# 19 more unread products in the prologue, and the steps of the second image and the first chunk placed anew

**Profile.** One profiled execution on the slowest core, in us unless ns is written; L12 is line 12 of the kernel. 1 busy time (PEld: TensorE's weight loads), 2 busy tenths in 40 slices (PEclk: granted clock), 3 DMA queues, 4 the chain that ended last, 5 costly groups with the idle time before them and its releaser, 6 DMA issues.

```text
span 596.0 us, 4935 instructions; the slowest of 8 cores (588.9 to 596.0 us)
## 1 busy us (share of the span) xinstructions
PE 392.2 (66%) x1378; PEld 137.9 (23%) x1378; DVE 510.4 (86%) x425; ACT 308.2 (52%) x380; POOL 388.5 (65%) x235
## 2 busy tenths in 40 slices
PE   7989785788385637873583479269776683445483
PEld 7844221254121102220120012022221120010020
DVE  3668588777979997969789999999999999999973
ACT  4223897854465337783564338535734673243412
POOL 0000376586999796868747676867996897686631
PEclk9689987859698757995596579669887985556597
DMA  6101118948213580057426831693048235910201
GB/s 196 72 1 71 42 49 159 203 122 238 81 35 91 177 196 20 15 147 205 147 109 179 232 120 52 216 223 113 35 146 224 95 111 171 268 48 16 98 0 70
DMA packets 23155, 71.40 MB, mean 120 GB/s; under 512 B 3156, under 2 KB 3668, under 8 KB 22616
## 3 DMA queue, kind: packets, MB, share of 16 engines
q1 hardware_dynamic: 22400, 69.48, 41.2%
q10 hardware_dynamic: 728, 1.61, 0.9%
HBM read 53.26 MB, written 12.06 MB: 110 GB/s over the span
## 4 chain that ended last, share of the span: by engine, by line
DVE 62%; PE 14%; DMA 6%; ACT 5%; issue 5%; POOL 4%; SPq 3%; DVEq 0%; ACTq 0%; POOLq 0%
DVE state L1366 35%; DVE banks L1347 19%; DMA xt<-in_x 3%; PE banks L1531 3%; POOL state L734 3%; DVE state L1361 2%; DMA dtq<-dt_scratch 2%; PE banks L1640 2%; DMA xs<-xn 1%; PE banks L1686 1%; DVE banks L1345 1%; PE banks L1714 1%; PE banks L1627 1%; SPq L518 1%; ACT decays L1058 1%
## 5 line engine op out<-in xcount | busy, mean ns | idle before, releaser
L734 POOL TENSOR_TENSOR state<-state,cg 128x1024 f32<-128x1024 f32 x127 | 298.7, 2355 | 95.5 <-DVE state L1366 78.2
L1366 DVE TENSOR_TENSOR_SCAN state<-decays,banks 128x1024 f32<-128x1024 f32 x112 | 256.0, 2285 | 5.2 <-ACT decays L1058 1.5
L1058 ACT ACTIVATE decays<-dtq,a_neg 128x1024 f32<-128x1024 f32 x112 | 126.6, 1146 | 146.2 <-DMA dtq<-dt_scratch 73.0
L1347 DVE TENSOR_TENSOR banks<-banks,uq 128x1024 f32<-128x1024 f32 x112 | 137.9, 1232 | 22.4 <-PE banks L1733 15.7
L1733 PE MATMUL banks<-bcs,late_w 32*128 32x512 f32 x112 | 45.2, 893 | 108.2 <-DVE banks L1347 106.7
L1766 PE MATMUL banks<-state,late_w 128*32 128x512 f32 x448 | 76.1, 762 | 17.4 <-POOL state L734 17.2
L1531 PE MATMUL banks<-xs,wtap 128*128 128x512 f32 x64 | 38.5, 754 | 17.8 <-DMA xs<-xn 13.5
L1733 PEld LDWEIGHTS banks<-bcs,late_w 32*128 32x128 f32 x112 | 11.2, 244 | 135.1 <-DVE banks L1347 130.0
L1345 DVE TENSOR_TENSOR banks<-banks,uq 128x1024 f32<-128x1024 f32 x16 | 19.7, 1232 | 12.0 <-PE banks L1728 10.7
L1766 PEld LDWEIGHTS banks<-state,late_w 128*32 128x32 f32 x448 | 10.0, 120 | 79.0 <-POOL state L734 57.8
L1531 PEld LDWEIGHTS banks<-xs,wtap 128*128 128x128 f32 x64 | 15.0, 247 | 41.4 <-issue 25.3
(11 more groups left out here) (244 smaller groups left out, 577.0 us busy)
## 6 DMA issues: line engine op xcount, KB each, us to landing
dtq<-dt_scratch SPq DMA_DIRECT2D x28, 512.0 KB, 5.7
uq<-u_scratch SPq DMA_DIRECT2D x28, 512.0 KB, 6.7
cg<-c_scratch SPq DMA_DIRECT2D x28, 512.0 KB, 5.7
xs<-xn SPq DMA_DIRECT2D x14, 256.0 KB, 5.3
x_scratch<-xt SPq DMA_DIRECT2D x2, 1024.0 KB, 5.6
cg<-c_halves_scratch SPq DMA_DIRECT2D x4, 512.0 KB, 8.2
xn<-x_scratch SPq DMA_DIRECT2D x2, 1024.0 KB, 6.8
dt_scratch<-dt SPq DMA_DIRECT2D x7, 256.0 KB, 5.3
```

Source lines behind the costliest of these rows:

```text
L734: pool.tensor_tensor(v, v, cg[:, k % C_SLOTS, :], ALU.mult).then_inc(gated, 1)
L1058: act.activation(decays[:, n % DECAYS, :], dtq[:, g % NQ, :], ACT.Exp, scale=a_neg[:, g:g + 1]).then_inc(decayed, 1)
L1347: dve.tensor_tensor(product, bp, uq[:, g % NQ, :], ALU.mult).then_inc(bx_done, 1)
L1366: dve.tensor_tensor_scan(state[:, n % STATES, :], decays[:, n % DECAYS, :], product, 0.0, ALU.mult, ALU.add).then_inc(scanned, 1)
```

**Timings so far.**

| what | before |
|---|---|
| time, median of 3 runs | 599.13 us (597.94 to 599.23) |
| time of the profiled execution | 597.78 us |
| its span on the slowest core, number 3 | 596.0 us |
| spans of the 8 cores | 588.9 to 596.0 us |
| busy: VectorE, TensorE, GpSimd, ScalarE | 510.4, 392.2, 388.5, 308.2 us |
| 112 scans of 1024 pixels, each | 2285 ns |
| 112 products ahead of them, each | 1232 ns |
| first product of the first chunk starts at | 71.49 us |
| load of the second image: issued, landed | 104.88, 117.66 us |

**Task.**

```python
x = x + words_step(group_norm(x))     # _L0_conv_ref
x = x + mamba_step(group_norm(x))     # _L1_conv_ref

def _L0_conv_ref(x, negative_dict):
    f_norm = x / jnp.linalg.norm(x, axis=1, keepdims=True)
    d_norm = negative_dict / jnp.linalg.norm(negative_dict, axis=1, keepdims=True)
    dist = (1.0 - jnp.einsum('bchw,nc->bnhw', f_norm, d_norm)) * 0.5
    index = jnp.argmin(dist, axis=1)
    replace = (jnp.min(dist, axis=1, keepdims=True) < 0.625)
    return x * (1.0 - replace) + negative_dict[index].transpose(0, 3, 1, 2) * replace

# _L1_conv_ref: layer norm over the channels, four chunks of 64 channels, for each chunk:
    xi, z = jnp.split(einsum('bld,ed->ble', x, in_proj_w), 2, axis=-1)
    xc = silu(causal_depthwise_conv4(xi) + conv_b)
    dt, Bs, Cs = split(einsum('bld,ed->ble', xc, x_proj_w))
    dt = softplus(dt @ dt_proj_w.T + dt_proj_b)
    h = exp(dt * A) * h + (dt * xc) * Bs          # scan over 1024 pixels, 128 x 16 states
    y = (h * Cs).sum() + xc * D_param
    y = (y * silu(z)) @ out_proj_w.T + skip_scale * x
# then a second layer norm, proj_w, proj_b
```

**Change tried.** The second group of unread products in the prologue grows from 10 to 23, and 6 more stand between the products that spread the indices and those that fetch the words: 19 in all. The step `first_xn0` (first half of the channels of the normed first image, on ScalarE) moves from half-step 2 of the first chunk to a place in the prologue. Many steps of the plans are at other half-steps or in another order; what each computes is the same. Because the new group takes a turn of the PSUM banks, the prologue's later steps use other banks.

```diff
@@ -61,45 +61,46 @@
 POOL_SEQ = {4: ["post_gate0", "post_gate1"], 15: ["prep_u"]}
 SP_SEQ = {3: ["group_load2"], 14: ["prep_bc_store"], 19: ["group_load3"], 20: ["prep_store"],
           21: ["prep_load0", "prep_load1", "prep_load2", "prep_c_load0", "prep_load3", "prep_c_load1"]}
-PE_BATCH = {(0, 18): ["w_sum"], (0, 22): ["c_mean0", "a_norm0", "a_norm1"], (0, 23): ["a_sim00"],
-            (0, 24): ["a_sim01"], (0, 25): ["a_sim10"], (0, 26): ["a_sim11"], (0, 28): ["a_sim20"], (0, 29): ["a_sim21"],
-            (0, 30): ["c_mean1", "a_sim30"], (0, 31): ["c_square0", "a_sim31"], (1, 3): ["a_index0"],
-            (1, 17): ["a_index1"], (1, 18): ["a_word00"], (1, 19): ["c_square1", "a_word01"], (1, 20): ["c_proj01"],
-            (1, 22): ["c_proj00"], (1, 23): ["a_word10"], (1, 24): ["a_word11"], (1, 25): ["c_proj11"],
-            (2, 0): ["c_proj10"], (2, 3): ["a_group1"], (2, 15): ["a_cen0"], (2, 17): ["a_cen1"],
-            (2, 19): ["a_square0"], (2, 20): ["a_square1"]}
-ACT_BATCH = {(0, 18): ["w_sum"], (0, 19): ["a_affine00"], (0, 20): ["a_affine01"], (0, 21): ["c_sq0"],
-             (0, 22): ["a_rn"], (0, 25): ["c_sq1", "a_near0"], (0, 28): ["a_near1"], (0, 29): ["c_msq0"],
-             (0, 30): ["a_near2"], (1, 0): ["c_msq1", "a_near3"], (1, 1): ["c_rs0"], (1, 5): ["a_index0"],
-             (1, 14): ["a_index1"], (1, 18): ["c_rs1"], (1, 20): ["c_keep01"], (1, 22): ["c_keep00"],
-             (2, 0): ["c_keep10", "c_keep11", "a_sum10"], (2, 1): ["a_sum11"], (2, 7): ["a_rstd1"],
-             (2, 10): ["a_affine10", "a_affine11"], (2, 12): ["a_keep0"], (2, 13): ["a_csq0"],
-             (2, 15): ["a_keep1"], (2, 16): ["a_csq1"], (2, 18): ["a_rs0"], (2, 20): ["a_rs1"], (2, 24): ["a_xn0"],
-             (2, 27): ["a_xn1"]}
-DVE_BATCH = {(0, 27): ["a_pick0"], (0, 31): ["a_pick1"], (1, 0): ["a_code0"], (1, 1): ["a_pick2"], (1, 3): ["a_code1"],
-             (1, 4): ["a_pick3"], (1, 7): ["a_code2"], (1, 9): ["a_code3"], (1, 20): ["a_mix00"],
-             (1, 22): ["a_mix01"], (1, 25): ["a_mix10"], (1, 27): ["a_mix11"], (2, 6): ["a_gm1"]}
-POOL_BATCH = {(0, 15): ["a_newton0"], (0, 25): ["w_less"], (0, 28): ["a_same0"], (0, 31): ["a_same1"],
-              (1, 1): ["a_which0"], (1, 2): ["a_same2"], (1, 3): ["a_which1"],
-              (1, 6): ["c_scale0", "a_same3"], (1, 8): ["a_which2"], (1, 9): ["a_hot0"], (1, 11): ["a_which3"],
-              (1, 17): ["a_hot1"], (1, 20): ["c_scale1"], (1, 28): ["a_x20"], (1, 30): ["a_x21"],
-              (1, 31): ["c_add01", "c_add00"], (2, 1): ["c_add11"], (2, 5): ["c_add10"], (2, 6): ["a_mom1"],
-              (2, 9): ["a_newton1"], (2, 21): ["a_scale0"], (2, 23): ["a_scale1"]}
-SP_BATCH = {(0, 10): ["xs3"], (0, 12): ["x2_back", "x_in"], (2, 4): ["out"], (2, 24): ["xs0"],
-            (3, 3): ["out_wait"], (3, 10): ["x2_store", "xs2"], (3, 16): ["xs1"]}
-
-
-
-PE_CHUNK0 = {0: ["first_z", "first_raw1", "first_bc1"], 8: ["prep_xc0", "prep_xc1"], 11: ["prep_z"],
-             13: ["prep_raw0"], 15: ["prep_raw1"], 20: ["prep_bc"]}
-ACT_CHUNK0 = {1: ["first_silu", "first_softplus"], 2: ["first_xn0"], 3: ["first_bc1"], 5: ["first_xn1"], 13: ["prep_silu"],
-              16: ["prep_softplus"], 20: ["prep_bc0"],
-              21: ["prep_bc1"]}
+PE_BATCH = {(0, 19): ["w_sum"], (0, 22): ["c_mean0"], (0, 23): ["a_norm0", "a_sim00", "a_sim01"],
+            (0, 24): ["a_norm1"], (0, 25): ["a_sim10", "a_sim11"], (0, 26): ["a_sim20"],
+            (0, 30): ["a_sim21", "c_mean1"], (0, 31): ["c_square0", "a_sim30"], (1, 0): ["a_sim31"],
+            (1, 3): ["a_index0"], (1, 18): ["a_word00"], (1, 19): ["c_square1", "a_index1"], (1, 20): ["c_proj01"],
+            (1, 22): ["c_proj00", "a_word01"], (1, 25): ["c_proj11", "a_word10"], (1, 26): ["a_word11"],
+            (2, 0): ["c_proj10"], (2, 2): ["a_group1"], (2, 14): ["a_cen0"], (2, 17): ["a_cen1"],
+            (2, 19): ["a_square0"], (2, 24): ["a_square1"]}
+ACT_BATCH = {(0, 18): ["a_affine00"], (0, 19): ["w_sum"], (0, 20): ["a_affine01"], (0, 21): ["c_sq0"],
+             (0, 22): ["a_rn", "a_near0"], (0, 25): ["c_sq1"], (0, 27): ["a_near1"],
+             (0, 29): ["c_msq0", "a_near2", "a_near3"], (1, 0): ["c_msq1"], (1, 1): ["c_rs0"], (1, 5): ["a_index0"],
+             (1, 16): ["a_index1"], (1, 18): ["c_rs1"], (1, 20): ["c_keep01"], (1, 22): ["c_keep00"],
+             (1, 31): ["a_sum10"], (2, 0): ["c_keep10", "a_sum11", "c_keep11"], (2, 7): ["a_rstd1"],
+             (2, 9): ["a_affine10"], (2, 10): ["a_affine11"], (2, 12): ["a_keep0"], (2, 15): ["a_csq0"],
+             (2, 17): ["a_keep1"], (2, 21): ["a_csq1"], (2, 22): ["a_rs0", "a_rs1"], (2, 24): ["a_xn0"],
+             (2, 25): ["a_xn1"]}
+DVE_BATCH = {(0, 30): ["a_pick0"], (0, 31): ["a_pick1"], (1, 0): ["a_code0"], (1, 1): ["a_pick2"],
+             (1, 3): ["a_code1"], (1, 4): ["a_pick3"], (1, 7): ["a_code2"], (1, 15): ["a_code3"],
+             (1, 22): ["a_mix00"], (1, 24): ["a_mix01"], (1, 26): ["a_mix10"], (1, 28): ["a_mix11"],
+             (2, 3): ["a_gm1"]}
+POOL_BATCH = {(0, 18): ["a_newton0"], (0, 25): ["w_less"], (0, 30): ["a_same0"], (0, 31): ["a_same1"],
+              (1, 3): ["a_which0", "a_which1", "a_same2"], (1, 6): ["c_scale0"], (1, 7): ["a_which2"],
+              (1, 9): ["a_same3", "a_hot0"], (1, 17): ["a_which3"], (1, 20): ["c_scale1", "a_hot1"],
+              (1, 26): ["a_x20"], (1, 29): ["a_x21"], (1, 31): ["c_add01", "c_add00"], (2, 1): ["c_add11"],
+              (2, 4): ["a_mom1"], (2, 5): ["c_add10"], (2, 10): ["a_newton1"], (2, 24): ["a_scale0"],
+              (2, 25): ["a_scale1"]}
+SP_BATCH = {(0, 7): ["x_in"], (0, 11): ["xs3"], (0, 14): ["x2_back"], (2, 6): ["out"], (2, 22): ["xs0"],
+            (3, 4): ["xs1"], (3, 6): ["out_wait"], (3, 7): ["xs2", "x2_store"]}
+
+
+
+PE_CHUNK0 = {4: ["first_z"], 5: ["first_raw1"], 6: ["first_bc1"], 9: ["prep_xc0"], 13: ["prep_xc1"],
+             14: ["prep_z", "prep_raw0"], 15: ["prep_raw1"], 21: ["prep_bc"]}
+ACT_CHUNK0 = {1: ["first_silu"], 3: ["first_softplus", "first_bc1"], 11: ["first_xn1"], 15: ["prep_silu"],
+              18: ["prep_softplus"], 20: ["prep_bc0"], 21: ["prep_bc1"]}
 DVE_CHUNK0 = {}
-POOL_CHUNK0 = {7: ["first_u1"], 19: ["prep_u"]}
-SP_CHUNK0 = {0: ["first_load0", "first_xs1"], 3: ["first_load1"], 4: ["first_bc_store", "first_load3"], 7: ["first_load2"],
-             8: ["group_load2"], 17: ["first_xs2", "group_load3", "prep_bc_store"], 18: ["prep_store", "prep_load0"],
-             19: ["prep_load1", "prep_load2"], 20: ["prep_c_load0", "prep_load3", "prep_c_load1"]}
+POOL_CHUNK0 = {6: ["first_u1"], 20: ["prep_u"]}
+SP_CHUNK0 = {0: ["first_xs1", "first_load0"], 4: ["first_load1"],
+             5: ["first_load3", "first_load2", "first_bc_store"], 8: ["group_load2"], 15: ["group_load3"],
+             17: ["prep_store", "prep_bc_store"], 18: ["prep_load0", "prep_c_load0", "prep_load1"],
+             19: ["first_xs2"], 20: ["prep_load2"], 26: ["prep_load3", "prep_c_load1"]}
 
 FIRST, LOOP, LAST = "first", "loop", "last"
 
@@ -158,9 +159,9 @@
 STATS = ["mean0", "square0", "mean1", "square1"]
 
 assert NB == 2
-PE_FIRST = (["warm28", "a_group0", "warm10", "set_words"]
+PE_FIRST = (["warm28", "a_group0", "warm23", "set_words"]
             + [n for h in range(2) for n in [f"set_norm{h}"] + [f"a_sim{i}{k}" for i in (2 * h, 2 * h + 1) for k in range(2)]]
-            + ["set_dtw", "set_pb", "set_busy10", "a_index0", "a_index1", "a_word00", "a_word10", "a_word01", "a_word11",
+            + ["set_dtw", "set_pb", "set_busy10", "a_index0", "a_index1", "set_busy6", "a_word00", "a_word10", "a_word01", "a_word11",
                "set_busy16", "a_group1", "set_busy18"]
             + ["a_" + w for w in STATS[:3]] + ["set_next", "a_square1", "prep_xc0", "prep_raw0", "set_bc0", "prep_xc1"])
 
@@ -1102,6 +1103,8 @@
             for q in range(NQ):
                 if q == 0:
                     keep_u(q)
+                if q == NQ - 1:
+                    do("first_xn0", "pro", -1, 0)
                 decay(0, 0, q)
                 if q:
                     keep_u(q)
```

**Predicted.** Bounds: a serial prologue chain, much on TensorE, and VectorE's few long waits from 71.49 us. 599.1 - 5.5 - 4 - 4 gives 585.6 us, raised to 587 us for returning waits; range 579 to 595 us.

**Outcome.** New time over old: 0.9747, so faster.

The kernel after the change takes 582.89 us (median of 4 runs, 581.83 to 587.24), the one before 598.54 us beside it (4 runs). The ratio is 0.9747, with a 95% interval of 0.9701 to 0.9793: 15 us or 2.5% faster. The profiled execution took 587.24 us, and its slowest core, number 2, has a span of 585.4 us.

What follows compares the result with a forecast made beforehand.

Steps and rivals of the forecast that it cites:

- Some of it comes back: Later waits: expected to take back part of what VectorE gains at the second image's first pick, counted at 4 us.
- The prologue's term: Prologue: 19 unread products fill TensorE's idle time and raise its clock, 3.8 us plus 1.7 us, together 5.5 us.
- The first chunk's 4 and 4 us: First chunk: two savings of about 4 us each, at the normed image's wait and the second image's first pick.
- The first 4 us: First chunk: earlier first_xn0, its earlier load and prep_xc1 split off shorten the normed image's wait, about 4 us.
- the other 4: First chunk: the second image's earlier load and later pick shorten VectorE's 7.09 us wait for the pick, 4 us.
- the naming of the load: First pick of the second image: wait linked to the image's load, issued at 104.88 us; part of a 4 us term.
- In the rest the moves cancel: Rest of the second image's steps: moves assumed to cancel, so nothing was counted.
- the 1.4 us that the forecast held back for waits that return: Whole kernel: the sum of 585.6 us was raised to 587 us, as some gain returns as other waits.
- The strongest way to a slower kernel: First chunk: image load sharing transfers with dt, u and first_xn0 holds up groups, clock drops; some 602 us; slower 0.08.

**Why the prediction was right on the time and wrong in three of its terms.**

The forecast was 587 us, between 579 and 595, and faster with a chance of 0.88; measured were 582.89 us, ratio 0.9747 (0.9701 to 0.9793).

**The main cause.** Most of the gain is the end of VectorE's waits for TensorE, in the first chunk above all. That chunk takes 66.2 us instead of 75.9 in the median of the cores, and still 66.2 us with the 19 products left out; the new places alone took the kernel to a ratio of 0.9814, 11 of the 15 us. Two waits ended there, one ahead of the ninth of the chunk's 16 products on VectorE (5.54 us on core 3 and 7.83 us on core 6 before) and one ahead of the first pick of the second image, VectorE's search for its best similarities (7.09 and 5.55 us). They stand in series: with the first chunk's steps alone at their new places its first half was 6.1 us shorter and the second 4.0 us longer, at a ratio of 0.9980 (0.9955 to 1.0005); with the image's steps alone the ratio was 0.9920. Some of it comes back, as forecast: on core 6 the two waits were 13.4 us and the chunk is 8.9 us shorter, since three places of it now wait 1.93 (0.28 before), 0.97 and 2.11 us. The 19 products give the rest, 4 us by the ratios; added alone to the kernel before they gave 2.6 us (0.9957, 0.9920 to 0.9994). The two don't differ beyond their intervals.

**The prologue's term was too large.** The forecast took 5.5 us for the part ahead of the first chunk, 3.8 for filling TensorE's first idle stretch and 1.7 for the second. Measured are 3.2 us in the median of the cores: VectorE's first product starts at 70.6 us before, at 70.6 us too with the new places alone, and at 67.4 us with the products as well (68.0 us with the products alone). The mechanism was as said: the clock from 15.40 to 19.80 us, behind the first hole, is 1.00 on core 3 instead of 0.50. But the rows were those of one core, the one whose clock was lowest there; it was 0.77 on core 0 and 0.60 on core 6 before. In the second stretch, from 36.50 to 42.00 us, cores 1, 4 and 5 had been granted 1.00 already and had nothing to win. On core 6 the second group of products with the words starts 2.6 us earlier, and VectorE's first product of the first chunk 3.8 us. These lines

```profile
19.77 5.33 PE L1640 MATMUL banks<-wordn_t,gt 128*128 128x256 f32 x16
...
26.64 3.70 PE L1640 MATMUL banks<-wordn_t,gt 128*128 128x256 f32 x16
```

are its timeline before, and these the one after:

```profile
18.80 3.69 PE L1643 MATMUL banks<-wordn_t,gt 128*128 128x256 f32 x16 [0.29 <-DVE wordn_t L1410]
...
24.03 3.70 PE L1643 MATMUL banks<-wordn_t,gt 128*128 128x256 f32 x16
```

On cores 2 and 3 of the profiled execution, granted 0.81 from 36 to 60 us against a mean of 0.93 before, the first product even came 2 us later than on the same cores before (72.6 and 73.2 us against 70.7 and 71.5). They pull the median gain down, but the six other cores won 2.5 to 3.8 us, still less than 5.5.

**The first chunk's 4 and 4 us had nearly the right sum and a wrong account.** The sum was 8 us against 9.7 measured, 5.9 us in the chunk's first half and 4.3 us in its second. The first 4 us were given to the earlier load of the normed image and the split of its products, the other 4 to the earlier load of the second image and the later pick, as if each could be had alone. Alone the first brings 1.5 us in this chunk; which of its steps ends the wait was not tried one by one. And the second image's load is not what held the pick: with the first chunk's steps alone at their new places its issue was at 102.84 us on core 6, with all new places but no products at 99.09 us, and ScalarE first used the image at 115.38 and at 115.34 us, without having waited for it (on core 3 of the kernel before it had waited 1.37 us, the longest of the eight). The step that failed is thus the naming of the load, though no run moved the load alone. What held the pick was the search on TensorE. On core 6 before,

```profile
122.17 6.99 PE L1627 MATMUL banks<-onef,cd 128*128 128x1 f32 x32
...
135.57 1.02 ACT L909 ACTIVATE sq<-banks,minus,rn 128x256 f32<-128x256 f32 x2 [4.69 <-PE banks L1640]
```

and after,

```profile
119.21 1.95 PE L1630 MATMUL banks<-onef,cd 128*128 128x1 f32 x16
...
122.83 1.84 PE L1630 MATMUL banks<-onef,cd 128*128 128x1 f32 x16
...
125.16 1.02 ACT L910 ACTIVATE sq<-banks,minus,rn 128x256 f32<-128x256 f32 x2
```

Before, both norms stand together and take 6.99 us on every core at a granted clock of 0.50; on core 6 TensorE had been busy for 1.52 of the 4.00 us from 116 to 120 us. After, each half takes under 2 us at 1.00 on the six cores without the clock of 0.81; on core 6 TensorE had been busy for all of the 4.20 us from 115.00 to 119.20 us. From ScalarE's last square of the image (at 120.87 and 116.37 us) to the scaled similarities the search took 14.7 us on core 6 and now takes 8.8 us. How much of that is the order and how much the clock that comes with it was not parted. Putting the norms, word products and scalings back to their old places cost 4.2 us of the chunk, putting the pick back three half-steps cost 2.0 us: the moves on TensorE, which the forecast didn't price, carry the most.

**"In the rest the moves cancel" was wrong.** The third chunk is 4.7 us shorter, the fourth 1.6 us longer, the second 0.8 us shorter: 3.9 us that the forecast lacked. With the third chunk's steps put back alone, that chunk took 65.7 us again (64.6 to 65.1 us on the four cores at full clock). Of VectorE's waits there, the two long ones are 0.7 us each on core 6 after, where they had been 3.7 and 3.3 us. The trace of core 3 before showed these waits as well, and the diff moved the steps beside them:

```profile
232.66 1.23 DVE L1347 TENSOR_TENSOR banks<-banks,uq 128x1024 f32<-128x1024 f32 x1 [4.01 <-PE banks L1733]
...
266.16 1.23 DVE L1347 TENSOR_TENSOR banks<-banks,uq 128x1024 f32<-128x1024 f32 x1 [3.30 <-PE banks L1733]
```

These 3.9 us, 1.7 us more in the first chunk and the 1.4 us that the forecast held back for waits that return outweigh the 2.3 us too much in the prologue; that is, roughly, the way from 587 to 583 us. That the forecast came within 5 us is in part luck: a term too large and one put at nothing offset each other.

**The strongest way to a slower kernel didn't come.** The load of the image beside those of dt and u was to hold up the first chunk; its first 8 products on VectorE take 31.8 us instead of 37.7, and the ninth waits 0.25 us even on the slowest core.

**What to carry to other kernels.**

Where an engine meets two long waits one behind the other, price them together: measured alone, each can show little of its worth, here 1.5 and 3.6 us in a chunk that both together made 9.7 us shorter. Before a wait is put down to the transfer at the head of its chain, see whether the engine that first uses the data was idle for it; here it was for 1.37 us at most, and the products behind it, their order and their clock, made up the wait of 5.5 to 7.2 us. Read a stage on all cores before a clock's cost is taken from it, since the slowest core's row is the worst case and not the term of the sum.

**What the hardware showed beyond that.**

A third level of the granted clock: 0.81. In stretches of 4 us, cores 2 and 3 of the profiled execution after the change were granted at most 0.81 from 28 to about 188 us, and 0.50 in between, while the six others reached 1.00. Core 2 and then core 1, from 36 to 60 us:

```profile
36.00:60.00 24.00, 23.00 (x76) 9.33 (x76) 17.67 (x43) 7.10 (x12) 0.00 (x0) 0.81 0.11 45
```

```profile
36.00:60.00 24.00, 21.35 (x80) 9.33 (x81) 19.24 (x45) 8.60 (x13) 0.61 (x1) 1.00 0.11 45
```

TensorE is at work longer for it. Core 2 and then core 6, stretch from 60 to 180 us:

```profile
60.00:180.00 120.00, 106.70 (x289) 39.08 (x289) 97.67 (x92) 83.55 (x113) 87.28 (x72) 0.72 0.45 115
```

```profile
60.00:180.00 120.00, 92.36 (x302) 31.97 (x302) 104.78 (x91) 87.66 (x118) 97.05 (x78) 0.85 0.48 127
```

It mostly comes by pairs of cores (0 and 1, 2 and 3, and so on), another one in other executions, in kernels with and without the extra products. In some kernels it came later: with the third chunk's steps put back two pairs, one on each die, had it from about 132 to 284 us, and with the search put back both pairs of one die. Its cost in the kernel before is small. If a pair's mean clock of 0.765 or less is taken as its sign (no core of a profiled execution that stayed clear of it has a mean under 0.773), 15 of 22 executions had it, and their slowest core lay 3.7 us over the median core, against 2.0 us in the others. After the change the slowest core of the profiled execution lies 9.5 us over it, so some of the gain of the other six cores doesn't reach that time; in the other executions it lies 2.7 to 5.2 us over. What sets it off was not found.

The Trainium skill's page "TensorE: Matmul & The Clock Gate", Part 1, tells of a peak-current limiter at 13/16 of the clock, 81.2%, that takes the whole die once three of its cores run dense products. The level agrees with the 0.81 in the rows.
